# Edge stage of a four-layer graph network on one core: the message arithmetic reordered, its parts moved between engines

### What does this kernel compute?

```python
pre = irrep_linear(x, W_pre0, b_pre0, W_pre1)
p0, p1 = split_irreps(pre)                                # 128 scalars, 128 vectors of 3
pd0 = p0[edge_dst]
ip1 = jnp.einsum('eum,eum->eu', p1[edge_dst], p1[edge_src]) / 3.0
s0 = jnp.concatenate([pd0, pd0, ip1], axis=-1)
...
w = ssp(edge_attr @ W_f1) @ W_f2 * (ssp(s0 @ W_s1) @ W_s2)   # ssp(x) = softplus(x) - log 2
w1, w2, w3, w4 = jnp.split(w, 4, axis=-1)                 # 128 columns each
x0e, x1e = split_irreps(x[edge_src])
sh0, sh1 = (edge_sh[:, 0], edge_sh[:, 1:4])
out0 = w1 * x0e * sh0[:, None] + w4 * (jnp.einsum('eum,em->eu', x1e, sh1) / jnp.sqrt(3.0))
out1 = w2[:, :, None] * x0e[:, :, None] * sh1[:, None, :] + w3[:, :, None] * x1e * sh0[:, None, None]
out = jax.ops.segment_sum(merge_irreps(out0, out1), edge_dst, num_segments=old_x.shape[0])
```

### What does the change do?

- The far node's ring has 5 slots (6 before), the ring of messages 3 (2 before).
- The columns of the second filter matrices are loaded as w4, w1, w2, w3. `weigh` makes w3 alone (256 elements of each partition, 1024 before).
- `cross_filter` multiplies the first filter's w4, w1 and w2, read from PSUM, with the dot product, the scaled scalars and the scalars, which lie side by side in the gathered row; `finish` multiplies the result with the second filter, from PSUM too. They stand in for `weigh`'s other three quarters, the first multiply of `messages` and its last.
- ScalarE's sixth scaling makes the scalars times sh0 instead of the third part of the dot product; that part is now multiplied and added on VectorE (`end_dots`). ScalarE no longer copies the filters out of PSUM, but for w3, and makes `take_q`, which GpSimd made.
- The edge features of both tiles are turned by one transpose of 71 columns instead of two matmuls.
- The stages stand in another order on three engines. GpSimd's was thirds, gather, take_q, add_inner, and is thirds, add_inner, gather.

```diff
-UNROLL = 6
+ATTRS = (TPS - 1) * REC + HID
+UNROLL = 5
...
-        c.w_f1 = sbuf(c, "w_f1", [TPS * HID, TPS * HID], F32, stack)
+        c.w_f1 = sbuf(c, "w_f1", [ATTRS, TPS * HID], F32, stack)
...
+            for n in range(2 * TPS):
+                rows = c.w_2[n * HID:n * HID + HID, :]
+                w = c.ins["L2_gnn_" + ("W_f2" if n < TPS else "W_s2")]
+                sp.dma_start(rows[:, 0:MUL], w[:, 3 * MUL:]).then_inc(loaded, 16)
+                sp.dma_start(rows[:, MUL:], w[:, 0:3 * MUL]).then_inc(loaded, 16)
...
-                sp.dma_start(c.w_f1[k * HID:k * HID + HID, k * HID:k * HID + HID], c.ins["L2_gnn_W_f1"]) \
+                sp.dma_start(c.w_f1[k * REC:k * REC + HID, k * HID:k * HID + HID], c.ins["L2_gnn_W_f1"]) \
...
-        inner = sb("inner", [P, TPS, MUL])
-        inner_t = c.pair[:, (NB + 8) * FB:(NB + 8) * FB + TPS, 0, :]
-        attr_t = c.pair[0:TPS * HID, (NB + 8) * FB + TPS, 0, :]
+        at = NB * FB
+        slots = [c.pair[:, at + n0:at + n1, 0, :] for n0, n1 in ((0, 18), (18, 24), (24, 28), (28, 30), (30, 32))]
+        msg = (slots[0].rearrange("p (k a) v -> p k a v", k=TPS), sb("messages_1", [P, TPS, SLOTS, MUL])[:],
+               sb("messages_2", [P, TPS, SLOTS, MUL])[:])
+        inner, *hot = (of[:, :, RAW - 1, :] for of in msg)
+        cross = slots[1].rearrange("p (k a) v -> p k a v", k=TPS)
+        weight = slots[2].rearrange("p (b k) v -> p b k v", k=TPS)
+        filter_2 = slots[3]
+        inner_t = slots[4]
+        attr_t = c.pair[0:ATTRS, at + 32, 0, :]
         soft = sb("soft", [P, P])
-        weight = c.pair[:, NB * FB:(NB + 4) * FB, 0, :].rearrange("p (b k a) v -> p b k a v", b=2, k=TPS)
-        msg = (c.pair[:, (NB + 4) * FB:(NB + 8) * FB, 0, :].rearrange("p (k a) v -> p k a v", k=TPS),
-               sb("messages", [P, TPS, SLOTS, MUL])[:])
         near_ps = psum(c, "near_ps", [P, TPS, D], stack)
         tail_ps = psum(c, "tail_ps", [P, D], stack)
         f_ps = psum(c, "f_ps", [P, TPS, D], stack)
         s_ps = psum(c, "s_ps", [P, TPS, D], stack)
         sum_ps = psum(c, "sum_ps", [P, D], stack)
-        inner_ps, attr_ps, hid_ps = tail_ps[:, 0:SUP], tail_ps[0:TPS * HID, SUP:SUP + P], tail_ps[:, SUP + P:D]
+        inner_ps, attr_ps, hid_ps = tail_ps[:, 0:SUP], tail_ps[0:ATTRS, SUP:SUP + P], tail_ps[:, SUP + P:D]
 
         @block.sync
         def _(sp):
@@ -1445,7 +1452,7 @@
         def _(pool):
             def gather(u):
 
-                freed(pool, msgs_ready, u, UNROLL)
+                freed(pool, crossed, u, UNROLL)
                 freed(pool, thirds_ready, u, UNROLL)
                 for k in range(TPS):
...
-            def take_q(u):
-
-                block_of = pool.value_load(c.block_reg[0:1, u:u + 1], min_val=0, max_val=NB - 1)
-                freed(pool, hid_ready, u, 2)
-                nc.gpsimd.tensor_copy(q[:, u % 2:u % 2 + 1, :, :], c.near[:, bass.ds(block_of, 1), :, Q_AT:Q_AT + HID]) \
-                    .then_inc(q_ready, 1)
-
             def add_inner(u):
 
                 r = u % UNROLL
...
-                nc.gpsimd.tensor_tensor(inner[:], far[:, r, :, 0:MUL], far[:, r, :, MUL:2 * MUL], ALU.add) \
+                nc.gpsimd.tensor_tensor(inner, far[:, r, :, 0:MUL], far[:, r, :, MUL:2 * MUL], ALU.add) \
                     .then_inc(ip_ready, 1)
                 pool.wait_ge(ip_ready, u * 2 + 1)
-                nc.gpsimd.tensor_tensor(inner[:], inner[:], far[:, r, :, 2 * MUL:3 * MUL],
+                nc.gpsimd.tensor_tensor(inner, inner, far[:, r, :, 2 * MUL:3 * MUL],
                                         ALU.add).then_inc(ip_ready, 1)
 
             def thirds(u):
 
-                b, r = u % 2, u % UNROLL
+                r = u % UNROLL
                 pool.wait_ge(weights_ready, u + 1)
-                freed(pool, sums_ready, u, 2)
+                freed(pool, sums_ready, u, MSGS)
                 nc.gpsimd.tensor_tensor(
-                    msg[b][:, :, 1:4, :], far[:, r, :, 4 * MUL:].rearrange("p k (m v) -> p k m v", m=3),
-                    weight[:, b, :, 2:3, :].to_broadcast([P, TPS, 3, MUL]), ALU.mult).then_inc(thirds_ready, 1)
+                    msg[u % MSGS][:, :, 1:4, :], far[:, r, :, 4 * MUL:].rearrange("p k (m v) -> p k m v", m=3),
+                    weight[:, u % 2, :, :].unsqueeze(2).to_broadcast([P, TPS, 3, MUL]), ALU.mult) \
+                    .then_inc(thirds_ready, 1)
 
             pool.wait_ge(index_made, 1)
-            staged([(5, thirds), (0, gather), (2, take_q), (2, add_inner)])
+            staged([(5, thirds), (2, add_inner), (0, gather)])
 
         @block.tensor
         def _(pe):
...
-                for k in range(TPS):
-                    last = nc.tensor.matmul(attr_ps[k * HID:k * HID + HID, :], c.recs[:, u * TPS + k, 0:HID],
-                                            c.ident[:], start=True, stop=True)
-                last.then_inc(turned, 1)
+                records = c.recs[:, u * TPS:u * TPS + TPS, :].rearrange("p k r -> p (k r)")
+                nc.tensor.transpose(attr_ps, records[:, 0:ATTRS], c.ident[:]).then_inc(turned, 1)
 
             def hidden(u):
 
...
             def filters(u):
                 pe.wait_ge(soft_shifted, u + 1)
-                freed(pe, weights_ready, u, 1)
+                freed(pe, firsts_ready, u, 1)
                 for n, to in ((0, f_ps[:, 0, :]), (1, f_ps[:, 1, :]), (2, s_ps[:, 0, :]), (3, s_ps[:, 1, :])):
                     rows = slice(n * HID, n * HID + HID)
                     last = nc.tensor.matmul(to, soft[rows, :], c.w_2[rows, :], start=True, stop=True)
-                last.then_inc(filtered, 1)
+                    if n % 2:
+                        last.then_inc(filtered, 1)
 
             def add_first(u):
                 pe.wait_ge(hot_ready, u + 1)
...
@@ -1578,41 +1578,45 @@
 
             def take_filter(u):
 
-                b = u % 2
-                act.wait_ge(filtered, u + 1)
-                freed(act, thirds_ready, u, 2)
-                freed(act, msgs_ready, u, 2)
-                got = f_ps[:].rearrange("p k (a o v) -> p k o a v", a=2, o=2)
-                to = weight[:, b, :, :, :].rearrange("p k (a o) v -> p k o a v", a=2)
+                act.wait_ge(filtered, u * 2 + 1)
+                freed(act, weights_ready, u, 1)
                 for k in range(TPS):
                     t = u * TPS + k
-                    nc.scalar.activation(to[:, k, 0, :, :], got[:, k, 0, :, :], ACT.Copy,
-                                         scale=c.recs[:, t, R_SH:R_SH + 1]).then_inc(filter_out, 1)
-                    nc.scalar.copy(to[:, k, 1, :, :], got[:, k, 1, :, :]).then_inc(filter_out, 1)
+                    last = nc.scalar.activation(filter_2[:, k, :], f_ps[:, k, 3 * MUL:], ACT.Copy,
+                                                scale=c.recs[:, t, R_SH:R_SH + 1])
+                last.then_inc(filter_out, 1)
+
+            def take_q(u):
+
+                block_of = act.value_load(c.block_reg[0:1, u:u + 1], min_val=0, max_val=NB - 1)
+                freed(act, hid_ready, u, 2)
+                nc.scalar.copy(q[:, u % 2:u % 2 + 1, :, :], c.near[:, bass.ds(block_of, 1), :, Q_AT:Q_AT + HID]) \
+                    .then_inc(q_ready, 1)
 
             def scale_vectors(u):
 
                 act.wait_ge(ip_ready, u * 2 + 2)
                 r = u % UNROLL
                 for k in range(TPS):
-                    for m in range(3):
-                        at = R_SH + 1 + m
+                    for to, of, at in ((0, 4, R_SH + 1), (1, 5, R_SH + 2), (2, 3, R_SH)):
                         last = nc.scalar.activation(
-                            far[:, r, k, m * MUL:(m + 1) * MUL], far[:, r, k, (4 + m) * MUL:(5 + m) * MUL], ACT.Copy,
+                            far[:, r, k, to * MUL:(to + 1) * MUL], far[:, r, k, of * MUL:(of + 1) * MUL], ACT.Copy,
                             scale=c.recs[:, u * TPS + k, at:at + 1])
                 last.then_inc(dots_ready, 1)
 
             def scale_firsts(u):
 
                 act.wait_ge(firsts_ready, u + 1)
+                of = msg[u % MSGS]
                 for k in range(TPS):
                     for m in BY_ACT[k]:
                         at = R_SH + 1 + m
-                        last = nc.scalar.activation(msg[u % 2][:, k, ADDED + 1 + m, :], msg[u % 2][:, k, RAW, :],
-                                                    ACT.Copy, scale=c.recs[:, u * TPS + k, at:at + 1])
+                        last = nc.scalar.activation(of[:, k, ADDED + 1 + m, :], of[:, k, RAW, :], ACT.Copy,
+                                                    scale=c.recs[:, u * TPS + k, at:at + 1])
                 last.then_inc(vectors_ready, 1)
 
-            staged([(4, take_filter), (3, take_turned), (5, scale_firsts), (3, take_hidden), (4, scale_vectors)])
+            staged([(2, take_q), (5, scale_firsts), (4, take_filter), (3, take_turned), (3, scale_vectors),
+                    (3, take_hidden)])
 
         @block.vector
         def _(dve):
...
```

(112 more changed lines are left out.)

### What did one profiled run look like?

How to read it: one execution, slowest core, us unless ns; L and a number is a source line. 1 busy time by engine, 2 the same in 40 slices (tenths; PEclk the granted TensorE clock), 3 DMA queues, 4 the chain that set the end, 5 groups by cost and what they waited for, 6 DMA issues and landing times. The chain is left out here.

```text
span 1516.8 us, 22426 instructions
## 1 busy us (share of the span) xinstructions
PE 1362.5 (90%) x6784; PEld 801.7 (53%) x6794; DVE 1107.9 (73%) x2005; ACT 743.2 (49%) x2013; POOL 732.7 (48%) x767
## 2 busy tenths in 40 slices
PE   5689899899998985999796699999999999985998
PEld 3245477644443475999775344444444444433443
DVE  8976588861407585899436699999999999986033
ACT  2145355400000354788512488788878878851100
POOL 0000299627770067010005788888888888830000
PEclk9889999999999897999768799999999999997999
DMA  8993000010000300260102544444444444401001
GB/s 234 60 164 105 1 2 1 14 39 16 16 16 2 112 10 13 84 108 1 36 3 97 187 145 143 155 143 147 152 140 153 151 138 156 143 9 62 1 14 42
DMA packets 98069, 122.05 MB, mean 80 GB/s; under 512 B 50193, under 2 KB 78289, under 8 KB 97953
## 3 DMA queue, kind: packets, MB, share of 16 engines
q1 hardware_dynamic: 81601, 49.06, 16.6%
q0 software_dynamic: 16352, 71.55, 14.8%
HBM read 100.22 MB, written 11.58 MB: 74 GB/s over the span
## 5 line engine op out<-in xcount | busy, mean ns | idle before, releaser
L637 POOL DMA_INDIRECT records<-recs,place_i x136 | 149.4, 1099 | 122.6 <-POOLq L878 44.0
L431 POOL TENSOR_SCALAR hot_i<-iota_row,il 128x128 f32<-128x128 bf16 x125 | 108.1, 881 | 179.1 <-DVE il L453 172.3
L1452 POOL DMA_INDIRECT far<-far_rows,far_node x150 | 167.3, 1115 | 44.3 <-issue 26.2
L1600 ACT ACTIVATE far<-far,recs 128x128 f32<-128x128 f32 x450 | 138.6, 386 | 0.0
L1058 PE MATMUL sum_ps<-wx,early_weights 128*128 128x65 f32 x1024 | 124.2, 276 | 0.0
L1058 PEld LDWEIGHTS sum_ps<-wx,early_weights 128*128 128x128 f32 x1024 | 121.9, 196 | 0.3
L367 PE MATMUL perm_ps<-hot_high,hot_low 128*128 128x400 f32 x272 | 97.3, 522 | 21.3 <-ACT hot_high L237 21.3
L752 PE MATMUL gcn_ps<-pair,hs 128*128 128x512 f32 x256 | 112.0, 600 | 3.2 <-DVE hs L820 3.2
L1497 PE MATMUL near_ps<-near_parts,hot_t 128*128 x450 | 89.0, 336 | 11.0 <-DVE hot_t L1629 11.0
L1589 ACT ACTIVATE pair<-f_ps,recs 128x256 f32<-128x256 f32 x150 | 72.1, 481 | 51.7 <-PE s_ps L1533 51.7
L530 PE MATMUL built_ps<-hot_i,hot_j 128*128 128x256 f32 x400 | 94.4, 379 | 0.0
(11 more groups left out here) (340 smaller groups left out, 3161.4 us busy)
## 6 DMA issues: line engine op xcount, KB each, us to landing
pair<-zeros SPq DMA_DIRECT2D x1, 8576.0 KB, 50.0
places<-local_rows SPq DMA_DIRECT2D x75, 64.0 KB, 3.8
s_high<-s_rows SPq DMA_DIRECT2D x8, 512.0 KB, 5.2
s_low<-s_rows SPq DMA_DIRECT2D x8, 512.0 KB, 7.3
records<-empty_record SPq DMA_DIRECT2D x1, 2925.0 KB, 61.0
far<-far_rows,far_node POOLq DMA_INDIRECT x150, 4.6
recs<-in_edge_attr SPq DMA_DIRECT2D x1, 2176.0 KB, 26.1
records<-recs,place_i POOLq DMA_INDIRECT x136, 2.2
```

The costliest lines, as they stand in the source:

```text
L431: nc.gpsimd.tensor_scalar(hot_i[:, g % 2, k, 1, :], c.iota_row[:], il[:, t + k:t + k + 1], None, ALU.is_equal).then_inc(hot_i_ready, 1)
L637: c.nc.gpsimd.indirect_dma_start(c.rows[:, :], bass.IndirectOffsetOnAxis(ap=c.place_i[:, t:t + 1], axis=0), c.recs[:, t, :], None).then_in ...
L1452: nc.gpsimd.indirect_dma_start(far[:, u % UNROLL, k, :], None, c.far[:, :], bass.IndirectOffsetOnAxis(ap=far_node[:, t:t + 1], axis=0)) \
L1600: last = nc.scalar.activation(far[:, r, k, m * MUL:(m + 1) * MUL], far[:, r, k, (4 + m) * MUL:(5 + m) * MUL], ACT.Copy, scale=c.recs[:, u ...
```

### What were the times without the change?

| | us |
|---|---|
| median of 3 runs | 1518.13 (1516.86 to 1519.11) |
| the profiled execution | 1518.56 |
| its span | 1516.8 |
| busy over the span: TensorE | 1362.5 (90%) |
| busy: VectorE | 1107.9 (73%) |
| busy: ScalarE | 743.2 (49%) |
| busy: GpSimd | 732.7 (48%) |

### What did the forecast say?

A ring of waits between VectorE and GpSimd bounds the edge stage. With the gathers in it, 0.14 + 1.55, 0.15 + 2.26, 0.15 + 1.81 and 1.9 make 7.96 us, 1.24 more, 92 us over about 74 rounds: 1609 us, range 1565 to 1640.

### Faster or slower?

Run time went up by 6.3%.

The changed kernel takes 1613.67 us (median of 4 runs, 1611.73 to 1616.73), the kernel before in the same comparison 1518.62 us (1516.86 to 1519.14): a ratio of 1.063, 95% interval 1.0609 to 1.065. It is slower by 95 us.

What follows compares the result with a forecast made beforehand.

Steps and rivals of the forecast that it cites:

- a circle of waits: Edge stage, VectorE and GpSimd: waits from hot_t to hot_t, every link filled, set the old round of 6.72 us.
- The forecast round: Edge stage after the change: 7.96 us from hot_t to hot_t, 1.24 more, 92 us over about 74 rounds.
- The inner sums: GpSimd's link after hot_t in the new circle: 1.55 us, starting 0.14 us after hot_t ends.
- VectorE's `end_dots`: The second may hold GpSimd's inner sums a few tenths of a microsecond longer, adding up to 20 us in all.
- the hand-over from the gathers to the thirds: On GpSimd, between the gathers' 2.26 us and the thirds' 1.81 us: 0.15 us.
- VectorE's piece: VectorE behind the thirds: three scaled additions, one 256-element addition, the one-hot matrices and hot_t, about 1.9 us.
- The way to the other side: Edge stage: the circle falls to about 5.5 us, TensorE sets 6.5 us, about 1502 us in all; faster had 0.12.
- The prediction's rival: GpSimd: a gather leaves it free for the thirds at once, so the circle falls to about 5.5 us; faster had 0.12.
- the rest of that step: With the circle at about 5.5 us, TensorE's sequence, 0.2 us shorter by one transpose, sets a round of 6.5 us.
- a hold by the thirds on the firsts: On VectorE, the firsts beside GpSimd's thirds end 0.55 us after them; ending that competition gives 0.55 us.
- the transpose of 71 columns and the lighter copies on ScalarE: Turning the features in one pass and ScalarE's freed copies lie off the circle and give nothing.

### Why was the prediction right, and where it missed?

**The main cause is the order of GpSimd's three stages.** The prediction said that a round of the edge stage is a circle of waits: VectorE's transposed one-hot matrix (`hot_t`) releases GpSimd's inner sums, the thirds follow (the third filter multiplied into the gathered vectors), VectorE's messages wait for the thirds, and the next `hot_t` stands behind the messages. The change puts the two gathers of a step into this circle, between the inner sums and the thirds; the time would rise from 1518 to 1609 us. It measured 1613.67 us, against 1518.62 us for the kernel before. With the gathers put back ahead of the inner sums and all else as changed, the kernel took 1541.82 us, 72 of the 95 us less; the kernel before with that order alone took 1629.55 us, 111 us more than without. So in the old arithmetic the order by itself costs more than the whole change, and in the new one it is three quarters of the loss.

**The circle's terms.** The forecast round was 7.96 us, 1.24 more than before; the trace has 8.00 us, 1.28 more. That the two lie so close is in part luck, as terms missed and cancelled. The inner sums took 1.78 us instead of 1.55, because the first of them started beside VectorE's `end_dots` (the two additions that end the dot product) and took 0.98 us; where `end_dots` came first it took 0.72. The prediction named this and left it out of its sum. The other way, the hand-over from the gathers to the thirds took 0.01 instead of 0.15 us, and VectorE's piece 1.84 instead of 1.9 us.

**How firmly the circle is closed.** The prediction had it close through the wait of the inner sums for `hot_t`. In the changed kernel the inner sums do start 0.13 to 0.14 us after each `hot_t` ends. Yet with that wait taken out the kernel did not get faster but took 1663.68 us: `hot_t` then stood beside the thirds and in 32 of 39 rounds took 2.05 to 2.59 us instead of 0.28, and a longer circle through TensorE, with the gathers in it too, took its place. So that wait is enough to account for the 8.00 us, but it was not the only thing that tied GpSimd and VectorE to each other. No run took it out of the kernel before; that its round was set by this circle, and not by VectorE's own list, which had no gap either, stays argued.

**The way to the other side.** The prediction's rival was that a gather would leave GpSimd free at once; the gathers would then cost the circle nothing, and TensorE would set a round of 6.5 us, 1502 us in all. The condition did not come true: two gathers held GpSimd's queue for 2.27 us. Nor did the rest of that step hold where the gathers were moved out of the circle: that run took 1541.82 us, and VectorE set a round of 7.00 us, though TensorE's own sequence was about 6.5 us (8.00 less 1.47 of waiting in the changed kernel). The step failed because it counted no wait and no hold on VectorE. Of the 7.00 us, 0.43 us were the wait for ScalarE's scaled third filter, new in this change, and 0.49 us the hold of the second `end_dots` by GpSimd's inner sum. With `end_dots` moved ahead of `hot_t` as well, that hold was gone and the time 1516.73 us, 0.9976 (0.9966 to 0.9985) of the 1519.85 us of the kernel before on that chip.

**Where the new arithmetic's gain went.** Before the change VectorE was busy for 6.73 us a round, but 0.8 of that was a hold by the thirds on the firsts (the first multiply of the messages, L1676 of the kernel before): 1.48 us beside the thirds, 0.68 us in the run of the old arithmetic with the gathers in their place. Its own work was about 5.9 us (6.73 - 0.80), and after the change it is about 6.1. Multiplying the filters straight from PSUM took the hold away, added 0.2 us of work and brought a wait of 0.43 to 0.54 us for ScalarE. Hence, with the order mended and `end_dots` moved, everything else in the change is worth 0.1 us a round (6.73 to 6.63), 3 us of the kernel's time. That the transpose of 71 columns and the lighter copies on ScalarE bring nothing fits the trace of the changed kernel, in which TensorE waits 1.47 us a round for VectorE's last step ahead of the filters; they were not tried alone.

**The hold.** The Trainium skill's page "SBUF — State Buffer", section "SBUF: two separate sides", says that VectorE and GpSimd share one pair of ports as an exclusive lock, held for a whole instruction: a VectorE operation in a two-port mode takes it, and one with two SBUF inputs does against a GpSimd operation that reads SBUF. The traces agree where they show it: the firsts and `end_dots`, with two SBUF inputs each, ended 0.55 and 0.15 us after the GpSimd operation beside them, while `cross_filter` and the product of near and far vectors, with one input from PSUM, took 0.94 to 0.96 us whatever GpSimd did.

### What carries over to other kernels?

Where engines walk fixed lists, look for the circle: follow one signal from an engine through the others back to its next occurrence, and add what stands in line on the way, the issue of DMAs too. A queue that is 14% idle, as GpSimd's was in the kernel before (busy for 43 of each 50 us), can still hold the round if the wrong one of its stages stands in that circle: moving the gathers cost 111 us without any new work. And a "busy" VectorE may be held by GpSimd; compare an operation's duration with and without GpSimd arithmetic beside it before counting what a rewrite would save.

### What did the runs show of the hardware beyond expectation?

- With the inner sums' wait for `hot_t` taken out, a bf16 `hot_t` of 256 elements, with one SBUF input, took up to 2.60 us beside GpSimd's thirds. In the round from 1100 us on (2.44 us) it was already waiting 0.55 us before the thirds started, while a gather was being issued, and still ended only after them. Where it started about 0.7 us before the thirds, beside a gather's issue too, it took 0.28 us. By what rule it was held, no run here shows.
- A gather's issue took 0.96 us, and 1.42 us beside two VectorE additions with two SBUF inputs.
- TensorE's granted clock was 1.00 in the changed kernel between 900 and 1400 us, but for 0.97 from 1250 to 1300 us, in rounds of 8.00 us with a wait of about 1.5 us ahead of the filters. It was 0.91 to 0.93 over the same time in the run without the inner sums' wait for `hot_t`, where the wait ahead of the filters reached 2.1 us between 1000 and 1200 us. Full speed is the 2.4 GHz level, and the mean below it means that part of the time was granted at 1.2 GHz. In a round of that run with a wait of 2.10 us the first message sums took 1.92 us, in the next, with 0.65 us, 1.10 us.
